# Middle products of the accumulation on GpSimd, and ring slots cleared in two steps

**Profile.** The page is one execution under the profiler, slowest core; times in us unless marked ns, Lnnn a source line. Parts: engine busy times, 40 slices in busy tenths (PEclk is TensorE's granted clock), DMA queues, the critical chain, the costliest instruction groups (busy, mean ns, idle before and its releaser), DMA issues. The chain is left out here.

```text
span 2822.9 us, 49673 instructions
## 1 busy us (share of the span) xinstructions
PE 1982.1 (70%) x14740; PEld 1727.4 (61%) x14741; DVE 1382.3 (49%) x3295; ACT 1013.9 (36%) x2676; POOL 952.0 (34%) x895
## 2 busy tenths in 40 slices
PE   5888889859999999988534555555555554555555
PEld 3666666547999999866334554545555554555555
DVE  7999998945111134233323444444444443444445
ACT  6878787833100011121312332322232332233323
POOL 2222222200000000000265655556555565555562
PEclk9989998979999999989555555555555555555555
DMA  1777677776878877655253444444444443444441
GB/s 47 114 107 122 103 109 110 116 162 226 313 285 288 293 281 290 200 173 165 63 150 111 116 118 113 120 117 117 118 120 115 122 125 109 120 118 114 126 122 51
DMA packets 226471, 415.72 MB, mean 147 GB/s; under 512 B 132014, under 2 KB 151492, under 8 KB 216644
## 3 DMA queue, kind: packets, MB, share of 16 engines
q1 hardware_dynamic: 187585, 334.92, 43.7%
q0 software_dynamic: 38784, 79.48, 10.6%
HBM read 347.87 MB, written 66.43 MB: 147 GB/s over the span
## 5 line engine op out<-in xcount | busy, mean ns | idle before, releaser
L2306 POOL DMA_INDIRECT attention_windowed_vkv<-kv_dram,ttention_windowed_vsrc x808 | 789.1, 977 | 589.2 <-DVE attention_windowed_vmsg L2474 357.0
L2410 PE MATMUL attention_windowed_vps_s<-attention_windowed_hot,attention_windowed_vmsg 128*104 128x32 f32 x1616 | 320.5, 363 | 632.2 <-DVE attention_windowed_vmsg L2474 588.1
L2410 PEld LDWEIGHTS attention_windowed_vps_s<-attention_windowed_hot,attention_windowed_vmsg 128*104 128x104 f32 x1616 | 296.0, 288 | 667.6 <-DVE attention_windowed_vmsg L2474 565.1
L2398 PE MATMUL attention_windowed_vps_e<-attention_windowed_vwe,attention_windowed_vattr 97*128 97x96 f32 x1616 | 405.0, 432 | 29.6 <-issue 24.9
L1214 PE MATMUL graph_layers_acc<-graph_layers_w_tab,graph_layers_g 125*96 125x125 f32 x3750 | 417.7, 269 | 0.0
L659 ACT ACTIVATE add_edges_hot_lo<-add_edges_hot_lo,parts 128x128 bf16<-128x128 bf16 x1212 | 371.5, 387 | 102.8 <-DVE add_edges_hot_lo L739 102.8
L1214 PEld LDWEIGHTS graph_layers_acc<-graph_layers_w_tab,graph_layers_g 125*96 125x96 f32 x3750 | 406.6, 163 | 0.0
L2398 PEld LDWEIGHTS attention_windowed_vps_e<-attention_windowed_vwe,attention_windowed_vattr 97*128 97x128 f32 x1616 | 366.9, 332 | 33.7 <-issue 26.6
L2339 ACT ACTIVATE attention_windowed_vmsg<-ttention_windowed_vscore 128x32 f32<-128x32 f32 x202 | 46.3, 229 | 927.6 <-DVE ttention_windowed_vscore L2470 658.9
L707 PE MATMUL add_edges_ps_four<-add_edges_hot,add_edges_hot_lo 128*128 128x200 bf16 x2424 | 347.3, 266 | 0.0
L2464 DVE TENSOR_TENSOR attention_windowed_vprod<-attention_windowed_vkv,attention_windowed_vps_q 128x384 f32<-128x384 f32 x202 | 111.3, 551 | 375.0 <-remote 335.7
(11 more groups left out here) (231 smaller groups left out, 2484.8 us busy)
## 6 DMA issues: line engine op xcount, KB each, us to landing
graph_layers_w_tab<-w_blocks SPq DMA_DIRECT2D x75, 1562.5 KB
graph_layers_c_tab<-c_blocks SPq DMA_DIRECT2D x75, 800.0 KB
w_blocks<-strip SPq DMA_DIRECT2D x25, 1562.5 KB, 14.8
attention_windowed_vattr<-in_attr_T SPq DMA_DIRECT2D x202, 192.0 KB
attention_windowed_vdrow<-dstf_dram SPq DMA_DIRECT2D x202, 192.0 KB
c_blocks<-add_edges_counts SPq DMA_DIRECT2D x25, 800.0 KB, 5.8
attention_windowed_vkv<-kv_dram,ttention_windowed_vsrc POOLq DMA_INDIRECT x808
ttention_windowed_q_rows<-q_dram SPq DMA_DIRECT2D x202, 18.0 KB
```

The costliest lines, as they stand in the source:

```text
L2306: nc.gpsimd.indirect_dma_start(out=kv[s][:, k, :], out_offset=None, in_=kv_dram, in_offset=bass.IndirectOffsetOnAxis(ap=src4[s][:, k:k + 1 ...
L2398: nc.tensor.matmul(ps_e[s % 2][:, k, :], attr[:, s, k * P:(k + 1) * P], wes[:], start=True, stop=True)
L2410: last = nc.tensor.matmul(ps_s[s % 2][:], msg[s][:, k, :], hot[s][:, k, :], start=k == 0, stop=k == Q4 - 1)
```

**Timings so far.**

| | before |
|---|---|
| median of 3 runs | 2816.32 us |
| profiled execution | 2824.68 us, span 2822.9 us |
| busy, whole span | PE 1982.1, DVE 1382.3, ACT 1013.9, POOL 952.0 us |
| L775 `add`, x202 | 240.1 us, 1189 ns each |
| L756 `third`, x101 | 69.0 us, 683 ns each |
| L761 `middle` on VectorE, x101 | 42.0 us, 416 ns each |
| L623 and L625, GpSimd clears of a slot, x23 each | 62.5 us each, 2719 and 2718 ns each |

**Reference program.**

```python
edge_index = jnp.stack([src, dst])
x = _layernorm(x + _L0_gnn_ref(x, ..., src, dst), axis=-1)
x = _layernorm(x + _L1_gnn_ref(x, edge_index, edge_weight, ...), axis=-1)
...
# inside, for each layer:
agg = jax.ops.segment_sum(msgs, dst, num_segments=x.shape[0])
deg = jax.ops.segment_sum(w_a, dst_a, num_segments=n)
```

**Patch.** GpSimd makes the middle products of tiles 4 to 7 of every batch; TensorE waits for them (`middle_hot_ready`) at the first of these tiles. A slot is no longer cleared by two memsets of 125 columns, but in two steps: its first 20 columns (`heads`) as soon as the counts are converted and the weights stored, its other 105 columns (`tail`) between the products of later batches; VectorE waits for each by its own semaphore. Two slot clears at the start (`clear(0, 1)` and `clear(1, 1)`, ScalarE in `examine_edges`) are now one GpSimd memset in `add_edges`, ahead of the memset that was there.

```diff
             pool.wait_ge(hi_f_ready, 1)
+            nc.gpsimd.memset(strip[:, :, :, slot(1)], 0.0).then_inc(strip_clear, 1)
             nc.gpsimd.memset(strip[:, :, :, slot(2).start:RING + REACH], 0.0).then_inc(strip_clear, 1)
-            for b in range(NT - 2):
-                if b % SLOTS_B == 0:
-                    pool.wait_ge(folded, b // SLOTS_B + 1)
-                    nc.gpsimd.memset(strip[:, :, :, RING:RING + REACH], 0.0).then_inc(cleared, 1)
+            def middle(g):
+                n, m, s = P // 2, G - BY_ACT, g % 2
+                table = middle2[:, g * G + BY_ACT:(g + 1) * G, :].unsqueeze(2).broadcast_to((P, m, n, 2))
+                hot_mid, lane_hot = (hot_lo[s][:, part, BY_ACT:G, :].rearrange("p g (a two) -> p g a two", two=2) for part in (2, 0))
+                pool.wait_ge(lo_ready, g + 1)
+                nc.gpsimd.tensor_tensor(hot_mid, lane_hot, table, ALU.mult).then_inc(middle_hot_ready, 1)
+            def heads(b):
                 pool.wait_ge(converted, b + 1)
-                nc.gpsimd.memset(strip[:, 0, :, slot(b)], 0.0).then_inc(cleared, 1)
+                nc.gpsimd.memset(strip[:, 0, :, slot(b).start:slot(b).start + REACH], 0.0).then_inc(heads_clear, 1)
                 pool.wait_ge(weights_stored[b % SLOTS_B], 16 * (b // SLOTS_B + 1))
-                nc.gpsimd.memset(strip[:, 1, :, slot(b)], 0.0).then_inc(cleared, 1)
+                nc.gpsimd.memset(strip[:, 1, :, slot(b).start:slot(b).start + REACH], 0.0).then_inc(heads_clear, 1)
+            def tail(b, table):
+                nc.gpsimd.memset(strip[:, table, :, slot(b).start + REACH:slot(b).stop], 0.0).then_inc(tails_clear, 1)
+            pool.wait_ge(middle_ready, 2)
+            for g in range(NG):
+                r, k = divmod(g + 2, 4)
+                middle(g)
+                if k < 2 and 0 <= r - 3 < NT - 2:
+                    tail(r - 3, k)
+                if k == 2 and r % SLOTS_B == 2 and r - 2 < NT - 2:
+                    pool.wait_ge(folded, r // SLOTS_B + 1)
+                    nc.gpsimd.memset(strip[:, :, :, RING:RING + REACH], 0.0).then_inc(overlap_clear, 1)
+                if k == 3 and 0 <= r - 2 < NT - 2:
+                    heads(r - 2)
...
+                            if e == BY_ACT:
+                                pe.wait_ge(middle_hot_ready, g + 1)
...
-            def middle(g, s):
-                n, m = P // 2, G - BY_ACT
-                table = middle2[:, bass.ds(g * G + BY_ACT, m), :].unsqueeze(2).broadcast_to((P, m, n, 2))
-                nc.vector.tensor_tensor(pairs(hot_lo[s][:, 2, BY_ACT:G, :], n), pairs(hot_lo[s][:, 0, BY_ACT:G, :], n), table, ALU.mult)
...
-                if r == 1:
-                    dve.wait_ge(strip_clear, 1)
+                if r < 2:
+                    dve.wait_ge(strip_clear, r + 1)
                 if reaches(r, 3):
-                    dve.wait_ge(cleared, 2 * (r - 2) + (r - 3) // SLOTS_B + 1)
+                    dve.wait_ge(heads_clear, 2 * (r - 2))
+                    dve.wait_ge(overlap_clear, (r - 3) // SLOTS_B + 1)
+                if reaches(r, 4):
+                    dve.wait_ge(tails_clear, 2 * (r - 3))
...
                     add(2 * g, 0, at[0])
-                    if more:
-                        middle(g + 1, s)
...
-            dve.wait_ge(middle_ready, 2)
-            middle(0, 0)
...
-            clear(0, 1)
-            clear(1, 1)
```

More of the change, by code:

```diff
@@ L566, in add_edges @@
         counts_stored = mem.sem("counts_stored")
-        cleared = mem.sem("cleared")
+        heads_clear = mem.sem("heads_clear")
+        tails_clear = mem.sem("tails_clear")
+        overlap_clear = mem.sem("overlap_clear")
+        middle_hot_ready = mem.sem("middle_hot_ready")
         folded = mem.sem("folded")
```

**Effect.** New time over old: 1.0091, so slower.

The kernel after the change takes 2839.96 us (median of 14 runs, 2814.03 to 2848.96), the kernel before in the same comparison 2814.33 us (14 runs, 2797.56 to 2823.06). The ratio is 1.0091 (95% interval 1.0063 to 1.0119): 0.9% slower, about 26 us. The profiled execution after has a span of 2839.6 us. In it the accumulation closes its last block at 616.3 us (start plus duration of the last `finish`, L803), against 587.3 us before (not about 610 us, as stated further up). So it is 29.0 us longer, while the rest of the span is 12 us shorter in these two executions; the loss lies in the accumulation.

A forecast was written before the change was run, and what follows sets the result against it. VectorE was taken to bound the accumulation wherever TensorE has its full clock. +42 us for VectorE held by GpSimd's product, less about 8 for shorter clears and the start, gave about 2850 us, range 2778 to 2885.

The forecast's parts named there:

- VectorE stands still while GpSimd multiplies: Accumulation: GpSimd's product, estimated at 1.17 us, begins with VectorE's `tiles` and `third` and holds VectorE, 0.84 us more per batch.
- The price, +0.84 us in about half of the batches, 42 us: Accumulation: product of 1.17 us less 0.33 us saved, in the about half of 101 batches bound by VectorE: +42 us.
- The stretch that the prediction took for slack: Accumulation from 500 to 600 us: granted clock 0.93, where VectorE was said to have slack.
- Removing VectorE's product is worth at most 33 us: Accumulation: one VectorE instruction less per batch, the next starting 0.33 us after it; at most 101 x 0.33 = 33 us.
- About 8 us less for shorter clears and the start: Smaller clears can end VectorE's 10.7 us of waits for GpSimd's clears; with the start, about 8 us less.
- The start is mostly given back: Start: ScalarE loses two clears of 2.8 us, mostly given back as GpSimd's first product waits behind 11.35 and some 5 us of memsets.

**Why the prediction was right about the cause and partly lucky in its sum.**

The main cause of the measured 0.9% loss: GpSimd's product starts when VectorE's lane matrix is done, just ahead of `third`, and `third`, VectorE's product of the lane matrix with the third part of the weights, which reads two operands in SBUF, stands still until the product has ended. Its mean went from 683 to 1374 ns (median 683 to 1523), 0.69 us times 101 = 70 us more on VectorE, where the product taken off had been worth only 33. The same product, released later so that it ran beside an add with one operand in PSUM, brought `third` back to 682 ns and the kernel to 0.979 of the kernel before (interval 0.973 to 0.9849).

The profiled executions bear the sum out. The accumulation closes its last block 29.0 us later in the changed kernel. VectorE spends 76 us more in three of its instructions with two SBUF operands (69.8 in `third`, 2.6 and 4.0 in those that make the one-hot matrices of places and of tiles), and 33 us less for the product taken off; its waits for GpSimd's clears, 10.7 us, are gone, and it starts 4.7 us sooner; its adds wait for TensorE as long as before, 23.5 and 23.0 us. Together that is 28 us.

- **VectorE stands still while GpSimd multiplies** (predicted without a row to show it): shown. With two GpSimd memsets in place of the product, `third` took 685 ns and the kernel 2750.53 us, 0.981 of the kernel before; with a GpSimd product of other tiles into a tile of its own, `third` still took 1449 ns in the execution that was traced. So it is neither any work of GpSimd nor a common tile. That it is GpSimd's reading of SBUF, and not its multiplying, is argued: the same product held nothing beside an add with one SBUF operand, but a GpSimd instruction that reads and does not multiply was not run. By the Trainium skill, page "SBUF — State Buffer", section "Who interferes with whom", a VectorE instruction with two SBUF inputs contends with a GpSimd instruction that reads SBUF and not with one that only writes. By the same page of the Trainium skill, section "Summary: rules for kernel authors", the one that issues second is blocked until the first has finished. The trace agrees in the usual batch: at 307.72 us the product began, 0.13 us ahead of `third`, and `third` ended 0.55 us after it. In two of the 101 batches, with starts 0.13 us apart in the same order, it was GpSimd that waited.
- **The price, +0.84 us in about half of the batches, 42 us**: nearly right in sum and wrong in both factors, so the sum is luck. A held `third` is 0.84 us longer (1.52 against 0.68), since VectorE waits only for what is left of the product when `third` comes. Less the 0.33 us of the removed product that is a net 0.51 us and not 0.84, and a batch at full clock took just that: 5.51 us (two starts of an add, 54.73 and 60.24 us) against 5.00 before (53.72 and 58.72). On the other side most batches pay, not half: 83 of the 101 had a held `third`, and in ten more the product held the making of the places or of the tiles instead. The stretch that the prediction took for slack was misread: VectorE is busy only 86.78 of 100 us from 500 to 600 us in the kernel before, but its accumulation ends at 587.3 us, and up to 585 us VectorE is busy 80.80 of 85. The net price in the trace is the 76 us less 33, 43 us.
- **What the product costs against the clears alone**: more than that price. The changed kernel is at 1.0091 of the kernel before, that with its clears alone at 0.990, so the product costs about 1.9%, some 53 us. In the profiled executions it closes the accumulation 66 us later: the 43 us, and 20 us because its adds wait 23.5 us for TensorE and those with the clears alone 3.5.
- **Removing VectorE's product is worth at most 33 us**: borne out. With the product off VectorE and not in its way, the kernel took 2743.25 us, with VectorE's product back 2775.29: 32 us. In the profiled executions the accumulation closes 24 us sooner, at 526.5 against 550.1 us: GpSimd's late first products make the adds wait 8 us longer for TensorE (11.9 against 3.5 us). The rest of the 32 us lies outside the accumulation and is not explained.
- **About 8 us less for shorter clears and the start**: too small. In the changed kernel VectorE's 10.7 us of waits for clears went, and its first instruction of the accumulation begins at 18.97 us, against 23.71 before: about 15 us. With the new clears alone the kernel even took 2775.29 us against 2804.05, 28 us less (interval of the ratio 0.9839 to 0.996). Not foreseen there were the adds' waits for TensorE: 4.3 us of idle time in all with the clears alone, 23.8 before.
- **The start is mostly given back**: right. In the changed kernel GpSimd's first two products begin at 36.73 us, behind its 5.30 and 11.35 us of memsets, and the second add waits 5.89 us for TensorE; it begins at 41.06 us against 42.13 before, so 4.7 us have become 1.1.

The timeline of the kernel after at that place (GpSimd, then VectorE):

```profile
20.15 5.30 POOL L620 MEMSET strip<- 128x6250 f32 x1
25.40 11.35 POOL L621 MEMSET strip<- 128x13500 f32 x1
36.73 2.03 POOL L628 TENSOR_TENSOR add_edges_hot_lo<-add_edges_hot_lo,add_edges_middle 128x512 bf16<-128x512 bf16 x2
...
41.06 1.20 DVE L797 TENSOR_TENSOR strip<-strip,add_edges_ps_four 128x1000 f32 x1 [5.89 <-PE add_edges_ps_four L734]
```

So 2850 us lay near the 2839.96 measured because the two wrong factors of the price came to nearly its true sum, 42 against 43 us, and the term for the clears was about 7 us too small.

The whole, as shares of the kernel before, which each run was compared with: the clears -1.0%; VectorE's own product gone, another -1.1%; the product in the way of `third`, +3.0% (from 0.979 to 1.0091, about 85 us). The sum is +0.9%. In the profiled executions the last of these steps is 90 us of accumulation, from 526.5 to 616.3: the 76 us on VectorE, and about 12 us more of the adds' waits for TensorE.

**What to carry to other kernels.**

Before work goes to GpSimd, look at which VectorE instructions will stand beside it: here a GpSimd product that reads SBUF cost nothing beside a VectorE add that takes one operand from PSUM (1188 ns, as before), and 0.84 us of its 1.10 us beside a product with both operands in SBUF. Then choose the semaphore that releases it: here one wait, on the places instead of the lanes, turned +0.9% into -2.1%. And measure the parts of a change apart: a good part (the clears, -1.0%) can hide the size of a bad one.

**What the runs showed of the hardware that had not been expected.**

Which of the two engines waits was not always the same. In two of the 101 batches of the changed kernel GpSimd waited: its product took 2.2 us and `third` its old 0.68, though the product began 0.13 us ahead of `third` just as where `third` was held. One of the two, GpSimd's line and then VectorE's:

```profile
374.29 2.19 POOL L628 TENSOR_TENSOR add_edges_hot_lo<-add_edges_hot_lo,add_edges_middle 128x512 bf16<-128x512 bf16 x1 [0.22 <-DVE add_edges_hot_lo L766]
```

```profile
374.42 0.68 DVE L783 TENSOR_TENSOR add_edges_hot_lo<-add_edges_hot_lo,add_edges_third 128x1024 bf16<-128x1024 bf16 x1
```

What decides it, the traces do not show. An execution in which GpSimd waited in most batches would have few held `third`s; whether the single 2763.25 us with the product on other tiles (the other three took 2819.13 us or more) was of this kind is not shown, as it has no trace.

The clears alone gained more than the waits for clears that they took away, and TensorE's granted clock goes with it. In the kernel before, 15.4 of the 23.0 us that the adds waited for TensorE lie at 187 to 203, 277 to 286 and 446 to 467 us, where the clock is 0.59, 0.53 and 0.60. The timeline of VectorE in the kernel before, with a wait for a clear that ended at 266.72 us and a later one for TensorE, and then its windows of 10 us:

```profile
266.72 0.68 DVE L739 TENSOR_TENSOR add_edges_hot_lo<-add_edges_lane_of,add_edges_lo 128x1008 bf16<-128x1008 bf16 x1 [1.49 <-POOL strip L625]
277.00 1.20 DVE L775 TENSOR_TENSOR strip<-strip,add_edges_ps_four 128x1000 f32 x1 [1.09 <-PE add_edges_ps_four L707]
```

```profile
250.00:260.00 10.00, 8.23 (x83) 5.94 (x84) 10.00 (x17) 10.00 (x31) 2.73 (x1) 1.00 1.21 160
...
270.00:280.00 10.00, 9.86 (x62) 6.49 (x63) 8.91 (x16) 8.93 (x25) 1.75 (x1) 0.59 1.23 147
...
280.00:290.00 10.00, 10.00 (x74) 6.31 (x72) 7.19 (x13) 5.61 (x20) 3.66 (x2) 0.73 0.20 63
```

The clock in the windows is 1.00 of 2.4 GHz from 250 to 270 us, 0.59 and 0.73 over the stretches from 270 and 280 us, so a part of each ran at 1.2 GHz. There TensorE is busy 9.86 and 10.00 of 10 us, and VectorE is the one that waits. Of the six waits for a clear (lanes at 93.8, 177.8, 266.7, 355.0, 439.0 and 530.4 us), four were followed within about 10 us by such a fall; after that at 355.0 the clock stayed at 1.00, and that at 93.8 came among clocks of 0.86 to 0.97. With the clears alone, and with the product beside the adds, no window between 70 and 500 us is below 1.00. That the waits bring the fall about is argued from this order, not shown: the changed kernel has no such wait and still has windows of 0.60 and 0.62 (270 to 280 and 400 to 410 us).
